# Two layers of cross-attention on one core: layer-1 context products in pairs, two more fill products, another order on VectorE

## The chip, the cores and the metric

The kernel runs on one core of one Trainium2 chip. The metric is the device time of one execution in microseconds (us); lower is better.

## The reference

Eight batches go through two layers. Layer 0 has 256 queries of 128 features against 512 context rows of 64 features, with the softmax over the queries (axis 1), a residual and a layer norm. Layer 1 has those 256 rows as queries against the same context, with the usual softmax, an output matrix and a residual.

```python
q = einsum('bte,ef->btf', emb, Wq) + bq          # layer 0
k = einsum('bml,le->bme', latent, Wk) + bk
v = einsum('bml,le->bme', latent, Wv) + bv
w = softmax(einsum('bte,bme->btm', q, k) / sqrt(E), axis=1)
x = einsum('btm,bme->bte', w, v) + emb
x = (x - mean(x)) * rsqrt(var(x) + EPS) * gamma + beta
Q, K, V = x @ Wq1 + bq1, ctx @ Wk1 + bk1, ctx @ Wv1 + bv1   # layer 1
weights = softmax(Q @ K^T * HIDDEN_DIM ** -0.5, axis=-1)
return x + (weights @ V) @ Wo + bo
```

## The kernel before

All loops are written out in Python, per engine and by hand, and the engines meet only in counting semaphores: `wait_ge` on one, `then_inc` on the other. There is no scheduler; what an engine does next is the next line of its block. TensorE's block is a loop over `i` from -1 to 12, a round, in which the steps of several batches stand behind one another: batch i's layer-0 scores, batch i-1's layer-0 values, batch i-4's transposed norm and its layer-1 key product, batch i-5's layer-1 scores, batch i-6's context product and batch i-7's output product. ScalarE, VectorE and GpSimd have loops of their own with other offsets; VectorE's `i` is one ahead of TensorE's.

The names of layer 0: `mm_g0` folds the queries with the keys' weights (L382), `mm_s0` makes the scores in two halves (L411, L412; batch 0 in L395), `max0` takes the maximum (VectorE, L759), `exp0` the exponentials (ScalarE, L619, L621), `divide_ctx` scales the context (GpSimd, L273), `mm_rT` multiplies both (L511), `copy_rT` brings that to SBUF (VectorE, L849), `mm_y` makes the values (L523), `add_x` adds the residual (L786), `variance` (L774, L777), `invert_std` (GpSimd, L283 to L289) and `norm` (halves on VectorE, L834, and ScalarE, L654) are the layer norm.

The names of layer 1: `mm_ynT` transposes the norm (L425), `copy_ynT` brings it to SBUF (ScalarE, L669), `mm_g1` makes the key product g1 (L432), `round_g1` (ScalarE, L631) and `low_g1` (VectorE, L752) split it in a rounded part and a remainder, `repeat_g1` casts the rounded part a second time into the other 64 partitions (VectorE, L853), and `mm_s1` makes the scores from them (L445, L446). Then `max1` (L792), `exp1` (ScalarE, L639), `mm_w1T`, four transposes of the weights for each of two halves of the queries (L459), with a copy of each half, on ScalarE (L646) and on VectorE (L805). `mm_r1T` is the context product (L477): four products of 64 columns, which go in turn to the lower and the upper 64 partitions of one bank; `copy_r1T` brings it to SBUF (ScalarE, L675). `mm_out` is the output product (L535) and `write_out` divides by the softmax's sum and adds the residual (VectorE, L815). The last batch has `mm_r1T_7`, `mm_out_7` and `write_out_7` in halves (L490, L501, L825).

The context reaches the scores as two rounded parts: VectorE rounds it by a cast from SBUF to SBUF (`round_cT_h1`, L843, batches 0 to 5), and GpSimd subtracts that from the context (`low_cT`, L264), a tensor of 64 x 512.

One bank of PSUM, `bank7`, serves three tensors in turn: g0 (all of it must be read before r1T may use the bank, so `mm_r1T` waits for `g0_l`), then r1T and the output product, which share the same half of it. Batch 5's pair is in a bank of the layer-0 scores. So `mm_r1T` of a batch waits until the batch before is written (`o_ready`).

`keep_busy` makes products of a zero tile with itself, whose result nobody reads (L347); `WARM` holds how many stand at the start, after the first weights' products, and after batch 0's `mm_g0`.

Of the kernel before, what the change touches and what calls it, by code (L numbers as in the profile page):

```python
# [30 lines left out]
P = 128  # L31
# [24 lines left out]
WARM = (10, 1, 1)  # L56
# [6 lines left out]
def build(nc, xT, xr, ctxT, ctx, packA, packB, wv0, residual, out):  # L63
    es = ExitStack()
    with es:
# [83 lines left out]
        R1T_5, OUT_5 = S0A[:, 0:T], S0A[:, 0:T].rearrange("p (n e) -> p n e", n=NT)  # L149
# [106 lines left out]
        def _(pool):  # L256
# [34 lines left out]
            def residual1(b):  # L291
# [8 lines left out]
                if b >= 2:  # L300
                    pool.wait_ge(o_ready, b - 1)
                pool.tensor_tensor(x1b[:, i], x1g[:, i], bias_bc[:, None, :].to_broadcast([P, NT, E]), ALU.add).then_inc(x1b_ready, 1)  # L302
# [38 lines left out]
        def _(pe):  # L341
# [120 lines left out]
            def mm_r1T(b):  # L462

                pe.wait_ge(w1T_ready[0], b + 1)
                pe.wait_ge(w1T_ready[1], b + 1)
                pe.wait_ge(c_in[load_of(b)], 16)
                if b == 5:
                    pe.wait_ge(w0_ready[0], B)
                else:
                    if b >= 1:  # L470
                        pe.wait_ge(o_ready, b if b < 6 else 5)
                    pe.wait_ge(g0_l, B - FP)
                if b >= 1:
                    pe.wait_ge(r1T_ready, b)
                for c in range(NM):
                    half = slice(L * (c % 2), L * (c % 2 + 1))
                    last = t.matmul((R1T_5 if b == 5 else R1T)[half], ctx_sb[:, b, c, 0:L], w1T[:, b % 2, c],  # L477
                                    start=(c < 2), stop=(c >= 2))
                last.then_inc(r1T_mm, 1)

            def mm_r1T_7(n):

                pe.wait_ge(w1T_ready[n], B)
                if n == 1:
                    pe.wait_ge(o_ready, 6)
                else:
                    pe.wait_ge(w0_ready[1], B)
# [38 lines left out]
            def mm_out(b):  # L526
                pe.wait_ge(r1T_ready, b + 1)
                if b == 0:
                    pe.wait_ge(prep_act, 3)
                if b != 5:  # L530
                    pe.wait_ge(g0_l, B - FP)
                    if b >= 1:
                        pe.wait_ge(o_ready, b if b < 6 else 5)
                for n in range(NT):
                    last = t.matmul((OUT_5 if b == 5 else OUT)[:, n], r1T[:, b % 2, n * P:(n + 1) * P], Wvo[:, :], start=True, stop=True)  # L535
# [11 lines left out]
            for i in range(-1, B + 5):  # L547
# [25 lines left out]
                if_batch(mm_r1T, i - 6)  # L573
# [13 lines left out]
        def _(act):  # L587
# [83 lines left out]
            def copy_r1T(b):  # L671
                act.wait_ge(r1T_mm, b + 1)
                if b >= 2:
                    act.wait_ge(out_mm, b - 1)
                a.activation(r1T[:, b % 2], R1T_5 if b == 5 else R1T, ACT.Copy).then_inc(r1T_ready, 1)  # L675
# [11 lines left out]
            for i in range(-3, B + 4):  # L687
# [7 lines left out]
                if_batch(copy_r1T, i - 5)  # L695
# [17 lines left out]
        def _(dve):  # L713
# [80 lines left out]
            def invert_z1(b):  # L794
                for n in range(NT):
                    dve.wait_ge(w1_ready[n], b + 1)
                if b >= 2:
                    dve.wait_ge(o_ready, b - 1)
                v.reciprocal(rz1[:, b % 2], z1[:, b % 2]).then_inc(rz1_ready, 1)
# [7 lines left out]
            def write_out(b):  # L807

                dve.wait_ge(out_mm, b + 1)
# [4 lines left out]
                for n in range(NT):  # L814
                    last = v.scalar_tensor_tensor(out=o_sb[:, b % 2, n], in0=(OUT_5 if b == 5 else OUT)[:, n], scalar=rz1[:, b % 2, n:n + 1],  # L815
                                                  in1=x1b[:, b % 2, n], op0=ALU.mult, op1=ALU.add)
                last.then_inc(o_ready, 1)

            def write_out_7(n):
# [6 lines left out]
                                       in1=x1b[:, 1, n], op0=ALU.mult, op1=ALU.add).then_inc(o_7_ready[n], 1)  # L826
# [121 lines left out]
```

## Time and profile before

| | us |
|---|---|
| median of 3 runs | 77.65 |
| lowest and highest run | 77.62 and 78.21 |
| the profiled execution | 77.79 |
| its span, first to last instruction | 76.0 |
| TensorE products busy (432) | 70.2 (92%) |
| VectorE busy (180) | 60.1 (79%) |
| ScalarE busy (161) | 55.8 (73%) |
| GpSimd busy (84) | 44.1 (58%) |

The profile is one execution. Its span leaves out what lies around the first and the last instruction, here 1.8 us. In the rows, PE is TensorE, DVE VectorE, ACT ScalarE, POOL GpSimd. An operand reads out<-in with the program's names, without buffer numbers; a product in f32 is two records. The duration of a record holds its latency, so records that follow each other overlap, and the distance of their starts is the pace. A bracket gives the idle time ahead of an instruction, if there was any to speak of, and what ended it.

### The profile page before, as it was taken

Reading aid. Unit: us, or ns where it says so; the run is one execution under the profiler, and the core shown is the slowest. Engines: PE = TensorE matmul, PEld = TensorE weight load, DVE = VectorE, ACT = ScalarE, POOL = GpSimd, SP = SyncE. Lnnn points to the kernel's source line nnn. Section 1 sums busy time; section 2 is a strip of 40 time slices with the busy share of each in tenths; the row PEclk is TensorE's granted clock in tenths of the full one; section 3 lists DMA queues with packets and bytes.
Section 4 is the critical chain, followed back from the end, with each engine's and each line's share of the span. In section 5 each row is a group of like instructions: output and inputs, shape, how many; then the busy total and the mean of one; then the engine's idle time right before and its main releaser. Section 6 shows DMA issues by size and latency. Waiting matters only on the chain.

```text
span 76.0 us, 1717 instructions
## 1 busy us (share of the span) xinstructions
PE 70.2 (92%) x432; PEld 51.6 (68%) x432; DVE 60.1 (79%) x180; ACT 55.8 (73%) x161; POOL 44.1 (58%) x84
## 2 busy tenths in 40 slices
PE   4999699999979989999999999999997999999970
PEld 3858465969648749698479857956964859486940
DVE  4458759499998999999959995975979878797640
ACT  3326999999999958999995985673376595939420
POOL 5948358477989868986981827536533770510200
DMA  0988899999632050000000020020020020100222
GB/s 11 239 236 255 211 263 330 226 270 292 230 73 82 6 132 4 0 0 0 9 0 0 0 69 0 0 73 1 9 63 6 0 73 0 47 22 0 69 76 70
DMA packets 5943, 6.55 MB, mean 86 GB/s; under 512 B 621, under 2 KB 4526, under 8 KB 5934
## 3 DMA queue, kind: packets, MB, share of 16 engines
q1 hardware_dynamic: 5550, 5.72, 27.2%
q0 software_dynamic: 160, 0.52, 2.8%
q10 hardware_dynamic: 224, 0.20, 1.0%
q8 instruction: 4, 0.07, 0.3%
q14 instruction: 5, 0.04, 0.2%
HBM read 5.39 MB, written 1.05 MB: 85 GB/s over the span
## 4 chain that ended last, share of the span: by engine, by line
PE 71%; DVE 9%; ACT 7%; issue 4%; DMA 4%; SPq 1%; DVEq 0%
PE WT L511 12%; PE WT L459 9%; PE bank L477 7%; PE S L445 6%; PE S L446 5%; PE WT L523 5%; PE bank L382 4%; PE bank L432 4%; DMA xT_sb<-in_xT 4%; PE bank L535 4%; PE S L411 3%; PE S L412 3%; PE bank L425 3%; ACT w L619 2%; DVE stats L774 2%
## 5 line engine op out<-in xcount | busy, mean ns | idle before, releaser
L511 PE MATMUL WT<-w,ctxz 128*65 128x256 f32 x64 | 15.3, 381 | 0.0
L759 DVE TENSOR_REDUCE nmax<-S 128x2 f32<-128x512 f32 x16 | 10.9, 684 | 1.4 <-PE S L412 1.2
L511 PEld LDWEIGHTS WT<-w,ctxz 128*65 128x65 f32 x64 | 8.5, 137 | 5.2 <-issue 1.2
L273 POOL TENSOR_TENSOR ctxz<-ctx_sb,rz 128x130 f32<-128x130 f32 x16 | 6.8, 423 | 8.3 <-DVE rz L766 8.1
L646 ACT ACTIVATE w1T<-WT 128x512 f32<-128x512 f32 x8 | 4.8, 596 | 8.6 <-PE WT L459 8.6
L792 DVE TENSOR_REDUCE nmax<-S 128x1 f32<-128x512 f32 x16 | 10.8, 677 | 0.2 <-PE S L446 0.2
L639 ACT ACTIVATE w<-S,nmax 128x512 f32<-128x512 f32 x16 | 11.0, 687 | 0.0
L264 POOL TENSOR_TENSOR cT_hl<-ctxT_sb,cT_h 64x512 fp32r<-64x512 f32 x8 | 10.1, 1267 | 1.5 <-DVE cT_h L843 1.5
L302 POOL TENSOR_TENSOR x1b<-x1g,bias_bc 128x256 f32<-128x256 f32 x8 | 5.8, 728 | 8.8 <-DVE o_sb L815 8.5
L459 PE MATMUL WT<-ident,w 128*128 128x128 f32 x64 | 9.7, 276 | 0.0
L459 PEld LDWEIGHTS WT<-ident,w 128*128 128x128 f32 x64 | 7.6, 140 | 3.0 <-issue 1.5
L411 PE MATMUL S<-g_hh,cT_hl 128*128 128x256 f32 x28 | 8.7, 333 | 0.9 <-ACT w L621 0.7
L445 PE MATMUL S<-cT_hl,g_hh 128*128 128x512 f32 x16 | 7.8, 486 | 0.7 <-DVE g_hh L853 0.7
L619 ACT ACTIVATE w<-S,nmax 128x256 f32<-128x256 f32 x16 | 7.5, 472 | 0.4 <-DVE nmax L759 0.2
L621 ACT ACTIVATE w<-S,nmax 128x256 f32<-128x256 f32 x16 | 7.5, 471 | 0.0
L412 PE MATMUL S<-g_lq,cT_h 97*128 97x256 f32 x28 | 7.4, 283 | 0.0
L411 PEld LDWEIGHTS S<-g_hh,cT_hl 128*128 128x128 f32 x28 | 5.3, 190 | 2.2 <-ACT w L621 2.0
L477 PE MATMUL bank<-w1T,ctx_sb 128*64 128x256 f32 x48 | 6.5, 391 | 0.0
L446 PE MATMUL S<-cT_h,g_lq 97*128 97x512 f32 x16 | 6.4, 398 | 0.0
L805 DVE COPY w1T<-WT 128x512 f32<-128x512 f32 x8 | 5.4, 676 | 0.8 <-PE WT L459 0.8
L298 POOL TENSOR_TENSOR x1g<-yn,res_sb 128x256 f32<-128x256 f32 x8 | 5.9, 738 | 0.0
L286 POOL TENSOR_TENSOR rstd<-var_eps,halves 128x2 f32<-128x2 f32 x8 | 5.9, 736 | 0.0
(99 smaller groups left out, 160.1 us busy)
## 6 DMA issues: line engine op xcount, KB each, us to landing
out<-o_sb SPq DMA_DIRECT2D x7, 128.0 KB, 1.8
ctx_sb<-in_ctx SPq DMA_DIRECT2D x4, 130.0 KB, 3.8
ctx_sb<-in_ctx SPq DMA_DIRECT2D x2, 260.0 KB, 6.9
xT_sb<-in_xT SPq DMA_DIRECT2D x4, 128.0 KB, 3.4
x_sb<-in_xr SPq DMA_DIRECT2D x4, 128.0 KB, 3.7
xT_sb<-in_xT SPq DMA_DIRECT2D x2, 256.0 KB, 5.9
ctxT_sb<-in_ctxT SPq DMA_DIRECT2D x2, 256.0 KB, 6.2
x_sb<-in_xr SPq DMA_DIRECT2D x2, 256.0 KB, 7.0
```

The lines of the kernel that those rows point to most:

```text
L264: pool.tensor_tensor(cT_hl[0:L, b], ctxT_sb[0:L, b * M:(b + 1) * M], cT_h1[0:L, b].bitcast(F32), ALU.subtract).then_inc(cT_ready, 1)
L411: t.matmul(S0[:, c], cT_hl[:, b, c * P:(c + 1) * P], g0_hh[:, b % 2], start=True, stop=False)
L412: last = t.matmul(S0[:, c], cT_h1[:, b, c * P:(c + 1) * P], g0_lq[:, b % 2], start=False, stop=True)
L445: t.matmul(S1[:, n], g1_hh[:, b % 2, n * P:(n + 1) * P], cT_hl[:, b], start=True, stop=False)
L446: t.matmul(S1[:, n], g1_lq[:, b % 2, n * P:(n + 1) * P], cT_h1[:, b], start=False, stop=True).then_inc(s1_mm[n], 1)
L459: last = t.transpose(WT[:, n, c], w1[:, b % 2, n, c * P:(c + 1) * P], ident[:, :])
L477: last = t.matmul((R1T_5 if b == 5 else R1T)[half], ctx_sb[:, b, c, 0:L], w1T[:, b % 2, c], start=(c < 2), stop=(c >= 2))
L511: last = t.matmul(RT, ctxz[:, b % 2, c], w0[:, b % 2, c], start=(c == 0), stop=(c == NM - 1))
L619: a.activation(w0[:, b % 2, 2 * h], S0[:, 2 * h], ACT.Exp, bias=nmax0[:, b % 2, 2 * h:2 * h + 1], accum_out=z0[:, b % 2, 2 * h:2 * h + 1])
L639: a.activation(w1[:, b % 2, n], S1[:, n], ACT.Exp, bias=nmax1[:, b % 2, n:n + 1], accum_out=z1[:, b % 2, n:n + 1]).then_inc(w1_ready[n], 1)
L759: v.tensor_reduce(nmax0[:, b % 2, 2 * h:2 * h + 2], S0[:, 2 * h:2 * h + 2], AX.X, ALU.max, negate=True).then_inc(nmax0_ready[h], 1)
L792: v.tensor_reduce(nmax1[:, b % 2, n:n + 1], S1[:, n], AX.X, ALU.max, negate=True).then_inc(nmax1_ready[n], 1)
```

## The change

The context products of batches 0 and 1, 2 and 3, 4 and 5 are made in one go in rounds 7, 9 and 11, where each round from 6 to 11 had one; the two results stand beside each other in `bank7`, and one copy takes both. Batch 6's, in round 12, goes to the bank of the layer-0 scores where batch 5's went. The output products come a round later than before, those of batches 4 and 5 both in round 12, and write into their own halves of the bank; `write_out` follows them. `x1b` has four buffers in place of two and `rz1` three. Of the fill products the middle number goes from 1 to 3. On VectorE, `repeat_g1` stands ahead of `variance`, and the cast of batch 5's context moves up from the end of pass 4 to the place ahead of the second `max0`.

```diff
-WARM = (10, 1, 1)
+WARM = (10, 3, 1)
...
-        rz1 = sb("rz1", [P, 2, NT])
+        rz1 = sb("rz1", [P, 3, NT])
...
-        x1b = sb("x1b", [P, 2, NT, E])
+        x1b = sb("x1b", [P, 4, NT, E])
...
+        R1T_PAIR = bank7.rearrange("p (a t) -> p a t", a=2)
+        OUTS = bank7.rearrange("p (a n e) -> p a n e", a=2, n=NT)
+        R1T_6 = S0A[:, 0:T]
...
-                if b >= 2:
-                    pool.wait_ge(o_ready, b - 1)
+                if b >= 4:
+                    pool.wait_ge(o_ready, b - 3)
...
+            def mm_r1T_pair(b):
+
+                for n in range(NT):
+                    pe.wait_ge(w1T_ready[n], b + 2)
                 pe.wait_ge(c_in[load_of(b)], 16)
+                pe.wait_ge(c_in[load_of(b + 1)], 16)
+                pe.wait_ge(g0_l, B - FP)
+                if b >= 2:
+                    pe.wait_ge(o_ready, b)
+                    pe.wait_ge(r1T_ready, b // 2)
+                for k in (b, b + 1):
+                    for c in range(NM):
+                        half = slice(L * (c % 2), L * (c % 2 + 1))
+                        last = t.matmul(R1T_PAIR[half, k % 2], ctx_sb[:, k, c, 0:L], w1T[:, k % 2, c], start=(c < 2), stop=(c >= 2))
+                    last.then_inc(r1T_mm, 1)
...
             def mm_out(b):
-                pe.wait_ge(r1T_ready, b + 1)
+                pe.wait_ge(r1T_ready, b // 2 + 1)
...
+                if b >= 1:
+                    pe.wait_ge(o_ready, 4 if b == 5 else b)
+                for n in range(NT):
+                    last = t.matmul(OUTS[:, b % 2, n], r1T[:, b % 2, n * P:(n + 1) * P], Wvo[:, :], start=True, stop=True)
...
                 if i < B + 4:
-                    if_batch(mm_out, i - 7)
+                    if_batch(mm_out, i - 8)
                 if_batch(mm_s1, i - 5, 0)
                 if i == B + 4:
+                    mm_out(4)
                     mm_out(5)
...
-                if_batch(mm_r1T, i - 6)
+                if i in (7, 9, 11):
+                    mm_r1T_pair(i - 7)
+                if i == B + 4:
+                    mm_r1T_6()
...
+            def copy_r1T_pair(b):
+                act.wait_ge(r1T_mm, b + 2)
+                if b >= 2:
+                    act.wait_ge(out_mm, b)
+                a.activation(r1T.rearrange("p a t -> p (a t)"), bank7[:, :], ACT.Copy).then_inc(r1T_ready, 1)
...
-                if_batch(copy_r1T, i - 5)
+                if i in (6, 8, 10):
+                    copy_r1T_pair(i - 6)
+                if i == 11:
+                    copy_r1T_6()
...
             for i in range(-1, B + 6):
+                if_batch(repeat_g1, i - 6)
                 if_batch(variance, i - 4)
-                if_batch(repeat_g1, i - 6)
...
                 if i < B + 5:
-                    if_batch(write_out, i - 8)
+                    if_batch(write_out, i - 9)
                 if i > 1:
                     if_batch(low_g0, i)
+                if i == 4:
+                    round_cT_h1(5)
...
-                if_early(round_cT_h1, i + 1)
+                if i < 4:
+                    if_early(round_cT_h1, i + 1)
```

TensorE from the scores of round 10 to the first scores of round 11, before; L477 is the context product (of batch 4, in row 147), L459 the transposes, L445 and L446 the scores:

```order
141 L459 MATMUL WT<-ident,w 128x128 x4
142 L425 MATMUL bank<-ident,yn 128x128 x2
143 L535 MATMUL bank<-Wvo,r1T 128x128 x2
144 L445 MATMUL S<-cT_hl,g_hh 128x512
145 L446 MATMUL S<-cT_h,g_lq 128x512
146 L432 MATMUL bank<-ynT,W 97x256
147 L477 MATMUL bank<-w1T,ctx_sb 64x256 x4
148 L459 MATMUL WT<-ident,w 128x128 x4
149 L445 MATMUL S<-cT_hl,g_hh 128x512
```

The same place in the changed kernel, where L461, L427, L542, L447, L448 and L434 are those steps:

```order
138 L461 MATMUL WT<-ident,w 128x128 x4
139 L427 MATMUL bank<-ident,yn 128x128 x2
140 L542 MATMUL bank<-Wvo,r1T 128x128 x2
141 L447 MATMUL S<-cT_hl,g_hh 128x512
142 L448 MATMUL S<-cT_h,g_lq 128x512
143 L434 MATMUL bank<-ynT,W 97x256
144 L461 MATMUL WT<-ident,w 128x128 x4
145 L447 MATMUL S<-cT_hl,g_hh 128x512
```

The context product has left this place; between g1 (L434) and the next scores only the four transposes are left.

TensorE at the end of round 11 and in round 12, before:

```order
156 L432 MATMUL bank<-ynT,W 97x256
157 L477 MATMUL S<-w1T,ctx_sb 64x256 x4
158 L459 MATMUL WT<-ident,w 128x128 x4
159 L445 MATMUL S<-cT_hl,g_hh 128x512
160 L446 MATMUL S<-cT_h,g_lq 128x512
161 L459 MATMUL WT<-ident,w 128x128 x4
162 L445 MATMUL S<-cT_hl,g_hh 128x512
163 L446 MATMUL S<-cT_h,g_lq 128x512
164 L535 MATMUL S<-Wvo,r1T 128x128 x2
165 L477 MATMUL bank<-w1T,ctx_sb 64x256 x4
166 L459 MATMUL WT<-ident,w 128x128 x8
```

And in the changed kernel, where L477 in row 153 is the pair of batches 4 and 5 and L487 batch 6's product:

```order
152 L434 MATMUL bank<-ynT,W 97x256
153 L477 MATMUL bank<-w1T,ctx_sb 64x256 x8
154 L461 MATMUL WT<-ident,w 128x128 x4
155 L447 MATMUL S<-cT_hl,g_hh 128x512
156 L448 MATMUL S<-cT_h,g_lq 128x512
157 L461 MATMUL WT<-ident,w 128x128 x4
158 L447 MATMUL S<-cT_hl,g_hh 128x512
159 L448 MATMUL S<-cT_h,g_lq 128x512
160 L542 MATMUL bank<-Wvo,r1T 128x128 x4
161 L487 MATMUL S<-w1T,ctx_sb 64x256 x4
162 L461 MATMUL WT<-ident,w 128x128 x8
```

Four products more stand between g1 and the scores, and two output products (x4, two batches) where there was one.

VectorE, around the variance of batch 3 and the repetition of batch 1's g1 (L752 is `low_g1`, L853 `repeat_g1`, L849 the copy of rT), before:

```order
67 L786 TENSOR_TENSOR y<-WT,x_sb 128x256
68 L766 RECIPROCAL rz<-z 128x2
69 L752 SCALAR_TENSOR_TENSOR g_lq<-bank,bg,g_hh 97x256
70 L774 BN_STATS stats<-y 128x6 x2
71 L777 BN_AGGR mv<-stats 128x2 x2
72 L853 CAST g_hh<-g_hh 64x256
73 L849 COPY rT<-WT 65x256
```

And in the changed kernel (L771, L872, L793, L796, L868):

```order
67 L805 TENSOR_TENSOR y<-WT,x_sb 128x256
68 L785 RECIPROCAL rz<-z 128x2
69 L771 SCALAR_TENSOR_TENSOR g_lq<-bank,bg,g_hh 97x256
70 L872 CAST g_hh<-g_hh 64x256
71 L793 BN_STATS stats<-y 128x6 x2
72 L796 BN_AGGR mv<-stats 128x2 x2
73 L868 COPY rT<-WT 65x256
```

The cast stands ahead of the variance, in every pass that has both.

## Rows read from the trace of the kernel before

**Rows 1.** The chain of waits: start us, us, what.

```profile
11.82 0.46 ACT w L621 x2
...
26.46 0.49 DVE stats L774 x2
...
57.42 0.47 DVE stats L774 x2
...
58.48 0.50 PE S L445
```

**Rows 2.** Timeline, rounds 9 to 12: start, us, engine, line, operation, [idle before <-releaser].

```profile
57.33 0.66 PE L459 MATMUL WT<-ident,w 128*128 128x128 f32 x4
...
62.34 0.66 PE L459 MATMUL WT<-ident,w 128*128 128x128 f32 x4
...
62.45 0.29 DVE L853 CAST g_hh<-g_hh 64x256 fp32r<-64x256 f32 x1
...
62.79 0.50 PE L445 MATMUL S<-cT_hl,g_hh 128*128 128x512 f32 x1
...
67.10 0.51 PE L445 MATMUL S<-cT_hl,g_hh 128*128 128x512 f32 x1
...
68.58 0.61 PE L535 MATMUL S<-Wvo,r1T 128*128 128x128 f32 x4
...
70.83 0.69 DVE L805 COPY w1T<-WT 128x512 f32<-128x512 f32 x1 [0.84 <-PE WT L459]
```

**Rows 3.** Timeline of TensorE: the ends of round 5 and of round 6.

```profile
30.03 0.60 PE L432 MATMUL bank<-ynT,W 128*97 128x256 f32 x2
...
32.19 0.60 PE L459 MATMUL WT<-ident,w 128*128 128x128 f32 x4
...
36.06 0.60 PE L432 MATMUL bank<-ynT,W 128*97 128x256 f32 x2
...
39.38 0.60 PE L459 MATMUL WT<-ident,w 128*128 128x128 f32 x4
```

**Rows 4.** The page's costliest groups: busy, mean ns of one, idle before, releaser.

```profile
L646 ACT ACTIVATE w1T<-WT 128x512 f32<-128x512 f32 x8 | 4.8, 596 | 8.6 <-PE WT L459 8.6
```

**Rows 5.** Line 843 (ns min/median/max), and the timeline from 19 to 21 us.

```profile
L843 DVE CAST cT_h<-ctxT_sb x6: 398/409/1059, 4.8 to 20.3; 64x512 fp32r<-64x512 f32 x6
...
19.27 0.40 POOL L273 TENSOR_TENSOR ctxz<-ctx_sb,rz 128x130 f32<-128x130 f32 x1
...
19.33 0.69 DVE L759 TENSOR_REDUCE nmax<-S 128x2 f32<-128x512 f32 x1
...
19.63 1.27 POOL L264 TENSOR_TENSOR cT_hl<-ctxT_sb,cT_h 64x512 fp32r<-64x512 f32 x1
...
20.34 0.85 DVE L843 CAST cT_h<-ctxT_sb 64x512 fp32r<-64x512 f32 x1
```

**Rows 6.** Timeline of GpSimd, VectorE and TensorE, 30 to 41 us.

```profile
30.87 1.27 POOL L264 TENSOR_TENSOR cT_hl<-ctxT_sb,cT_h 64x512 fp32r<-64x512 f32 x1
...
31.74 0.47 DVE L774 BATCH_NORM_STATS2 stats<-y 128x6 f32<-128x128 f32 x2
...
32.77 0.42 DVE L849 COPY rT<-WT 65x256 f32<-65x256 f32 x1
...
36.72 1.27 POOL L264 TENSOR_TENSOR cT_hl<-ctxT_sb,cT_h 64x512 fp32r<-64x512 f32 x1
...
39.58 0.42 DVE L849 COPY rT<-WT 65x256 f32<-65x256 f32 x1 [0.85 <-PE WT L511]
...
40.30 0.60 PE L459 MATMUL WT<-ident,w 128*128 128x128 f32 x4
```

**Rows 7.** Timeline of TensorE, 1 to 9 us.

```profile
1.05 2.31 PE L347 MATMUL S<-warm 128*128 128x256 bf16 x10 [1.05 <-DVE warm L717]
...
4.20 1.17 PE L382 MATMUL bank<-xT_sb,W 128*97 128x256 f32 x2
...
8.08 0.60 PE L382 MATMUL bank<-xT_sb,W 128*97 128x256 f32 x2
```

More of the change, by code:

```diff
@@ L460, in mm_w1T, with mm_r1T_6 @@
                 last.then_inc(w1T_mm[n], 1)
-            def mm_r1T(b):
-                pe.wait_ge(w1T_ready[0], b + 1)
-                pe.wait_ge(w1T_ready[1], b + 1)
+            def mm_r1T_pair(b):
+                for n in range(NT):
+                    pe.wait_ge(w1T_ready[n], b + 2)
                 pe.wait_ge(c_in[load_of(b)], 16)
[L467 to L474, printed above, removed]
+                pe.wait_ge(c_in[load_of(b + 1)], 16)
[8 more added lines that the diff above has]
+                    last.then_inc(r1T_mm, 1)
+            def mm_r1T_6():
+                for n in range(NT):
+                    pe.wait_ge(w1T_ready[n], 7)
+                pe.wait_ge(c_in[load_of(6)], 16)
+                pe.wait_ge(w0_ready[0], B)
                 for c in range(NM):
                     half = slice(L * (c % 2), L * (c % 2 + 1))
-                    last = t.matmul((R1T_5 if b == 5 else R1T)[half], ctx_sb[:, b, c, 0:L], w1T[:, b % 2, c],
-                                    start=(c < 2), stop=(c >= 2))
+                    last = t.matmul(R1T_6[half], ctx_sb[:, 6, c, 0:L], w1T[:, 0, c], start=(c < 2), stop=(c >= 2))
                 last.then_inc(r1T_mm, 1)
@@ L669, in copy_ynT, with copy_r1T_6 @@
                 a.activation(ynT[:, b % 2], YNT, ACT.Copy).then_inc(ynT_ready, 1)
-            def copy_r1T(b):
-                act.wait_ge(r1T_mm, b + 1)
+            def copy_r1T_pair(b):
+                act.wait_ge(r1T_mm, b + 2)
                 if b >= 2:
-                    act.wait_ge(out_mm, b - 1)
-                a.activation(r1T[:, b % 2], R1T_5 if b == 5 else R1T, ACT.Copy).then_inc(r1T_ready, 1)
+                    act.wait_ge(out_mm, b)
+                a.activation(r1T.rearrange("p a t -> p (a t)"), bank7[:, :], ACT.Copy).then_inc(r1T_ready, 1)
+            def copy_r1T_6():
+                act.wait_ge(r1T_mm, 7)
+                act.wait_ge(out_mm, 5)
+                a.activation(r1T[:, 0], R1T_6, ACT.Copy).then_inc(r1T_ready, 1)
             def copy_r1T_7(n):
@@ L796, in invert_z1 @@
                     dve.wait_ge(w1_ready[n], b + 1)
-                if b >= 2:
-                    dve.wait_ge(o_ready, b - 1)
-                v.reciprocal(rz1[:, b % 2], z1[:, b % 2]).then_inc(rz1_ready, 1)
+                if b >= 3:
+                    dve.wait_ge(o_ready, b - 2)
+                v.reciprocal(rz1[:, b % 3], z1[:, b % 2]).then_inc(rz1_ready, 1)
             def copy_w1T(b):
@@ L807, in write_out @@
             def write_out(b):
-                dve.wait_ge(out_mm, b + 1)
+                dve.wait_ge(out_mm, 6 if b == 4 else b + 1)
                 dve.wait_ge(x1b_ready, b + 1)
@@ L814, in write_out @@
                 for n in range(NT):
-                    last = v.scalar_tensor_tensor(out=o_sb[:, b % 2, n], in0=(OUT_5 if b == 5 else OUT)[:, n], scalar=rz1[:, b % 2, n:n + 1],
-                                                  in1=x1b[:, b % 2, n], op0=ALU.mult, op1=ALU.add)
+                    last = v.scalar_tensor_tensor(out=o_sb[:, b % 2, n], in0=OUTS[:, b % 2, n], scalar=rz1[:, b % 3, n:n + 1],
+                                                  in1=x1b[:, b % 4, n], op0=ALU.mult, op1=ALU.add)
                 last.then_inc(o_ready, 1)
```

15 lines of the change are left out of this document (5 added, 10 removed).

## The prediction

> **What bounds the kernel now.** I read the chain of waits first, in order of time, and then, for each stretch, the timeline of the engine that it names. Round i below is pass i of TensorE's loop. The reader is to see three stretches. Up to 25 us the chain runs mostly over ScalarE's exponentials, which follow on one another; from 26.46 us VectorE carries it, by variance and what is queued behind it [rows 1]. From 28 us until round 9 the chain lies on TensorE, product behind product. Then comes the only long wait of the second half: in round 9 TensorE has ended its four transposes, begun at 57.33 us, and the scores of layer 1 start at 58.48, because VectorE does a variance (57.42) ahead of the repetition that these scores need [rows 1, 2]. Rounds 10 and 11 show a loop that closes on itself: scores at 58.48, 62.79 and 67.10, 4.31 us apart both times, each 0.05 us behind the end of the repetition (62.45 + 0.29) [rows 1, 2]. The loop goes through the transposes, ScalarE's copies, the layer-1 key product g1, its rounding, and VectorE. TensorE's context product r1T and four transposes happen to fill the wait in it. So work that leaves TensorE shortens the rounds up to 9, not round 10; work that comes to TensorE lengthens rounds 9, 11 and 12.
>
> **The change, part by part.** The profiled execution took 77.79 us (span 76.0, and 1.8 around it), 0.14 above the median of 77.65. The sum is made on its rows and the difference added to the median.
>
> Context products. One stage costs more than its products. In round 5, which has none, TensorE goes from g1 at 30.03 to the transposes at 32.19: ten records in 2.16 us, 0.216 each. Round 6 has the stage between and takes from 36.06 to 39.38, 3.32 us. So a stage is 1.16 us, while its eight records, which run side by side in two halves, are four steps of 0.216, or 0.86 [rows 3]. The other 0.30 us is spent going into the half-width products and out of them. The trace shows no two stages behind one another. Bounds: a pair is 1.16 + 0.86 = 2.02 us if the 0.30 is paid once, 2.32 if twice. I take 2.02, since within the stage the records keep the step. The output product is four records of half the columns, 4 x 0.11 = 0.45 us (0.61 with the latency of the last) [rows 2].
>
> What becomes of TensorE, round by round, if nothing else ends last: round 6 loses its stage (-1.16). Round 7 loses an output product and has a pair for a stage (-0.45 + 0.86), which makes -0.75. Round 8 loses its stage: -1.91. Round 9 has a pair for a stage, so its transposes come at 57.33 - 1.91 + 0.86 = 56.28, and four steps later, at 56.73, the next scores can start, where they started at 58.48. The repetition no longer stands behind the variance; in the variance's place it would end at 57.42 + 0.32 - 1.91, about 55.9. So TensorE ends last, and the lead is 1.75 us. Round 10 has no stage now, and gains nothing by it: its loop of 4.31 us stays, with TensorE idle for about 1.2 us where the stage was. The scores come at 61.04. Round 11 has the pair of batches 4 and 5, which the loop cannot hide: transposes came 62.34 - 58.48 = 3.86 after the scores, now 0.86 later, and the scores follow 0.45 after them, at 61.04 + 3.86 + 0.86 + 0.45 = 66.21, where they came at 67.10 [rows 2]. Round 12 makes two output products and batch 6's stage where it made one and that stage: +0.45. VectorE's last copy, which waits for TensorE, goes from 70.83 to 70.39 [rows 2], and the last products, outputs and the store follow it as before. Sum: -0.44 us.
>
> The copies and buffers. Three ScalarE copies of twice the length (0.60 by the row of that shape) stand for six shorter ones. ScalarE sat idle 8.6 us ahead of that very row's copies, waiting for TensorE [rows 4], so the saving is worth nothing, and the longer copy ends well before the output products that read it, a round later. x1b's four buffers take a wait from GpSimd, rz1's three one from VectorE; neither was in the chain. The pair of batches 2 and 3 newly waits for batch 1's output to be written, the pair of 4 and 5 for batch 3's. Behind such a wait all of TensorE is queued, but the write follows an output product that stands three steps ahead in the same round.
>
> Repetition ahead of variance. VectorE's work is the same, and in round 9 the pair covers what the exchange would have gained. Its price lies earlier, in rounds 6 and 7, and comes from GpSimd. When VectorE casts SBUF to SBUF while GpSimd's long subtraction (1.27 us) runs, the cast does not end until 0.29 us after it: 20.34 + 0.85 = 21.19, against 19.63 + 1.27 = 20.90; undisturbed it takes 0.40 [rows 5]. The repetition is such a cast. Today it comes after the variance and misses the subtraction. Variance and repetition fill the time from 31.74 to the copy of rT at 32.77, 1.03 us; 0.29 and a gap of 0.03 are the repetition, 0.71 the variance [rows 2, 6]. Moved up, the cast is issued at 31.74, while the subtraction begun at 30.87 runs to 32.14; as the variance comes later, GpSimd's work behind it slips by some 0.25 (an estimate, below the 0.32 of the repetition), to 32.39. The cast then ends at 32.68 and the copy starts 0.71 later, at 33.39: 0.62 late. In round 7 the same again. There VectorE was free at 39.58 - 0.85 = 38.73; the cast comes up 1.03 before that and 0.62 late, at 38.32; the subtraction ends at 36.72 + 1.27 + 0.6 = 38.6, the cast at 38.9, and the copy of rT starts at 39.6, where it started at 39.58 after 0.85 us of idle time [rows 6]. That idle time is what round 6's gain would have used. The transposes that need this copy came at 40.30 and could come 1.16 sooner; with the copy (0.42) ended at 40.02, they come 0.28 sooner. Price: +0.88. Bounds: 0, if this cast is not held up, and 0.88. I take 0.88, the nearest row being a cast beside that same subtraction.
>
> The early cast. The cast of batch 5 moves ahead of the reduction at 19.33 [rows 5], in the stretch that ScalarE bounds. That row shows no idle time ahead of it, so the cast comes up at most some 0.15 earlier, near 19.2, and of its 0.40 up to 0.3 falls on the reduction; the exponentials wait for the reduction, but also for ScalarE's own queue. What stands behind the cast (variance, the norm) comes sooner and brings TensorE's first transposes of yn forward, but not ScalarE. Bounds: -0.1 and +0.3; I take +0.05, since two queues share the delay. A worse end is a rival below.
>
> Fills. Two more, of at most 2.31 / 10 = 0.23 each [rows 7]. They stand ahead of the x product at 4.20, which waits for its load, so most of their time falls into that wait; what is left moves the product and, behind it, ScalarE's exponentials [rows 1]. Bounds 0 and 0.46; I take 0.10.
>
> Sum: -0.44 + 0.88 + 0.05 + 0.10 = +0.59, or 78.38 in place of 77.79; from the median 78.24, say 78.2.
>
> **The rivals.**
> No collision: the repetition's cast runs beside the subtraction. For it: it is half as long as the casts in the row. Against it: the same operation on the same engine. Then 77.65 - 0.44 + 0.15 = 77.4.
>
> The clock comes sooner. The granted clock reads 1.000 for the whole span, but at 4.20 two records of the x product take 1.17 us and at 8.08 the same two take 0.60 [rows 7]: the pace of 1.2 and of 2.4 GHz, with the rise between. TensorE stood idle just ahead of 4.20, and the fills close that gap; if the rise then comes before the x products, they take half: some 0.6 less ahead of ScalarE's first exponential. The Trainium skill, "TensorE: Matmul & The Clock Gate", section "What's actually happening", says that the slow clock is the default and that activity releases it, which speaks for this; no row here shows that the gap delayed it. Time: 78.2 - 0.6 = 77.6, and with no collision 76.8.
>
> The pair pays the 0.30 twice. All three pairs stand where TensorE ends last: 78.2 + 0.9 = 79.1, slower.
>
> Slower by the early cast: if it loses its turn to GpSimd's queue. There the division at 19.27 and the subtraction at 19.63 follow without a gap [rows 5]. If the cast gets in only behind the subtraction, at 20.90, the reduction starts at about 21.1 in place of 19.33, and ScalarE's queue, which bounds that stretch, is up to 1.8 late: 80.0. It decides if the cast comes up after 19.27. The Trainium skill, "SBUF — State Buffer", section "Who interferes with whom", says that whichever of VectorE and GpSimd issues first holds their common port for the whole instruction, and the other blocks. By that rule the cast, if up before 19.27, goes ahead of the division, and this rival falls; by the same rule the collision in rounds 6 and 7 stands. The held-up cast above agrees with it; no row shows two waiting at once.
>
> **How the numbers follow.** Collision, the forecast: 0.42, at 78.2. No collision: 0.27, at 77.4. Clock sooner: 0.13, at 77.6 or 76.8. Pair pays twice: 0.10, at 79.1. Cast loses its turn: 0.08, at 80.0. About 1%, 0.78 us, is what can be told from no change: 76.87 and 78.43 are the bounds. Faster by more takes a quarter of no collision (0.07), most of the clock (0.08) and 0.03 of the forecast: 0.18. Slower takes a quarter of the forecast (0.10) and most of the last two (0.14): 0.24. Within 1%: 0.58. The range 77.0 to 79.1 leaves out the lost turn and the clock with no collision.
>
> **What would show it.** Right: one run of sixteen context records per pair taking about 2.0 us; TensorE idle for over 1 us in round 10 and not in 9; scores of rounds 10, 11 and 12 at intervals of 4.3 and 5.2; two repetition casts of 0.6 us and more in place of 0.29. Wrong: casts of 0.29 throughout and a copy of rT near 38.7; a round 10 shorter than 4.2 us; a reduction near 21 us; x products at full clock before 6 us.

## The result

The changed kernel is 0.6% slower: its median is 78.42 us, that of the kernel before, in the same rounds, 77.99, and their ratio is 1.0062, with a 95% interval of 1.0036 to 1.0087. The medians, here and below, are of all runs, of which some, here four of the kernel before's (79.82 to 81.45 us), fell in a slower state, while the ratios and intervals leave those runs out. The profiled execution took 78.44 us (span 76.6, granted clock 1.000). The lines of the functions move: L445 is now L447, L459 is L461, L849 is L868, L853 is L872, GpSimd's L264 is L266.

The chain of waits of the changed kernel, in the stretch where it leaves TensorE:

```profile
59.74 0.51 PE bank L434 x2
60.25 0.03 issue
60.28 0.57 ACT g_hh L642
60.85 0.02 issue
60.87 0.49 DVE g_lq L771
61.37 0.02 issue
61.39 0.74 DVE g_hh L872
62.14 0.04 issue
62.18 0.50 PE S L447
```

In [rows 1] the chain left TensorE at 57.42, for variance. That is gone. What TensorE waits for now, one round later, is the repetition itself: the cast that took 0.29 us [rows 2] takes 0.74. The timeline of GpSimd, VectorE and TensorE, rounds 9 to 12, shows what lies beside it:

```profile
55.15 1.95 PE L477 MATMUL bank<-w1T,ctx_sb 128*64 128x256 f32 x16
...
57.44 0.48 PE L447 MATMUL S<-cT_hl,g_hh 128*128 128x512 f32 x1
...
61.25 0.72 POOL L304 TENSOR_TENSOR x1b<-x1g,bias_bc 128x256 f32<-128x256 f32 x1
...
61.39 0.73 DVE L872 CAST g_hh<-g_hh 64x256 fp32r<-64x256 f32 x1
...
62.18 0.50 PE L447 MATMUL S<-cT_hl,g_hh 128*128 128x512 f32 x1 [1.29 <-DVE g_hh L872]
...
64.92 1.95 PE L477 MATMUL bank<-w1T,ctx_sb 128*64 128x256 f32 x16
...
67.21 0.48 PE L447 MATMUL S<-cT_hl,g_hh 128*128 128x512 f32 x1
...
71.38 0.69 DVE L824 COPY w1T<-WT 128x512 f32<-128x512 f32 x1 [0.47 <-PE WT L461]
```

The scores that end rounds 9, 10 and 11 come at 57.44, 62.18 and 67.21, where they came at 58.48, 62.79 and 67.10 [rows 2]. A lead of 1.04 us at the end of round 9 is 0.61 a round later and gone after two. The cast falls on GpSimd's add of the residual (61.25 to 61.97) and ends 0.15 after it. The same engines in rounds 5 to 7, to set beside [rows 6]:

```profile
26.32 0.42 POOL L275 TENSOR_TENSOR ctxz<-ctx_sb,rz 128x130 f32<-128x130 f32 x1
26.46 0.43 DVE L872 CAST g_hh<-g_hh 64x256 fp32r<-64x256 f32 x1
...
31.15 1.27 POOL L266 TENSOR_TENSOR cT_hl<-ctxT_sb,cT_h 64x512 fp32r<-64x512 f32 x1
32.00 0.56 DVE L872 CAST g_hh<-g_hh 64x256 fp32r<-64x256 f32 x1
...
33.22 0.40 DVE L868 COPY rT<-WT 65x256 f32<-65x256 f32 x1
...
37.14 1.26 POOL L266 TENSOR_TENSOR cT_hl<-ctxT_sb,cT_h 64x512 fp32r<-64x512 f32 x1
38.20 0.35 DVE L872 CAST g_hh<-g_hh 64x256 fp32r<-64x256 f32 x1
...
39.20 0.40 DVE L868 COPY rT<-WT 65x256 f32<-65x256 f32 x1
...
39.70 0.63 PE L461 MATMUL WT<-ident,w 128*128 128x128 f32 x4
```

Both forecast collisions are there, and smaller than forecast: 0.56 and 0.35 us in place of 0.29. A third was not forecast: the cast of batch 0 at 26.46 meets GpSimd's division of the context and takes 0.43.

**A measure for small differences.** Runs of one kernel lie up to 1 us apart (the changed one from 77.86 to 78.93), and part of that arises before 8 us. The timelines of TensorE in two kernels with the same three fills, the changed one and the one with variance first (below):

```profile
5.44 1.06 PE L384 MATMUL bank<-xT_sb,W 128*97 128x256 f32 x2
...
7.65 0.69 DVE L778 TENSOR_REDUCE nmax<-S 128x2 f32<-128x512 f32 x1
```

```profile
5.43 0.60 PE L384 MATMUL bank<-xT_sb,W 128*97 128x256 f32 x2
...
7.23 1.48 DVE L778 TENSOR_REDUCE nmax<-S 128x2 f32<-128x512 f32 x2
```

The same two records take 1.06 us in one and 0.60 in the other, the paces of 1.2 and 2.4 GHz by their length alone (the granted clock reads 1.00 in both), and the first reduction starts 0.42 us apart. So I compare kernels by a stretch that leaves the start out: from VectorE's reduction of batch 3 at 17.96 in the kernel before (18.15 in the changed one) to the end of the write of batch 6 (72.32 and 72.93). The expectations below call these batch 4 and the last write; the numbers are these. All of the table is worked out from starts and ends in the timelines, in us after the start of the stretch; a round ends with the start of the scores that open the next.

| kernel | start | end of round 5 | 9 | 10 | 11 | end of stretch |
|---|---|---|---|---|---|---|
| before | 17.96 | 15.93 | 40.52 | 44.83 | 49.14 | 54.36 |
| changed | 18.15 | 16.00 | 39.29 | 44.03 | 49.06 | 54.78 |
| variance first | 17.86 | 15.77 | 38.96 | 43.31 | 48.34 | 54.06 |
| fewer fills | 17.89 | 15.99 | 39.30 | 44.05 | 49.08 | 54.80 |
| add held | 18.02 | 15.86 | 39.15 | 43.43 | 48.46 | 54.18 |
| cast late | 17.71 | 16.01 | 39.30 | 44.04 | 49.07 | 54.78 |
| before, with the swap | 17.71 | 16.04 | 40.03 | 44.71 | 49.01 | 54.23 |
| singles | 17.71 | 15.86 | 39.15 | 43.44 | 47.75 | 53.50 |
| singles, variance first | 18.01 | 15.80 | 38.98 | 43.28 | 47.58 | 53.32 |
| the same, fewer fills | 17.91 | 15.79 | 38.98 | 43.27 | 47.57 | 53.31 |
| singles, swap from pass 9 | 18.15 | 15.82 | 38.94 | 43.24 | 47.54 | 53.27 |

Three kernels that differ in fills and early cast alone agree to 0.02 us over the stretch, while their starts differ by 0.44. So it holds differences that the runs' times blur. Each is one profile, though, and up to round 5 an execution can still win or lose 0.14: the changed kernel and the one with the add held are the same up to round 10 and stand that far apart at the end of round 5. From there on kernels with the same instructions agree to 0.03.

### The profile page after: what moved, and what is told of

Read it like the earlier page. It is cut to its first block, busy times and chain, and to the rows that moved or that the text cites. A ratio compares the mean times of both kernels' runs of the same rounds, so it can differ in the third digit from the quotient of the medians.

```text
span 76.6 us, 1706 instructions
## 1 busy us (share of the span) xinstructions
PE 69.9 (91%) x434; PEld 52.0 (68%) x434; DVE 60.8 (79%) x180; ACT 55.7 (73%) x158; POOL 43.7 (57%) x84
## 4 chain that ended last, share of the span: by engine, by line
PE 66%; ACT 16%; DVE 9%; issue 5%; DVEq 0%; ACTq 0%
PE WT L461 10%; PE WT L520 9%; PE bank L477 7%; PE S L447 5%; PE S L448 5%; PE S L349 4%; PE bank L434 4%; PE bank L542 4%; ACT w L632 4%; ACT w L630 4%; PE WT L532 3%; PE bank L384 3%; ACT cT_hl L670 3%; DVE nmax L778 3%; ACT g_hh L622 2%
## 5 line engine op out<-in xcount | busy, mean ns | idle before, releaser
L266 POOL TENSOR_TENSOR cT_hl<-ctxT_sb,cT_h 64x512 fp32r<-64x512 f32 x8 | 10.1, 1264 | 1.5 <-DVE cT_h L862 1.5
L461 PEld LDWEIGHTS WT<-ident,w 128*128 128x128 f32 x64 | 7.4, 141 | 3.7 <-issue 2.1
L461 PE MATMUL WT<-ident,w 128*128 128x128 f32 x64 | 9.8, 277 | 0.1
L447 PE MATMUL S<-cT_hl,g_hh 128*128 128x512 f32 x16 | 7.8, 486 | 1.3 <-DVE g_hh L872 1.3
L448 PE MATMUL S<-cT_h,g_lq 97*128 97x512 f32 x16 | 6.4, 398 | 0.0
L285 POOL TENSOR_SCALAR var_eps<-mv 128x2 f32<-128x2 f32 x8 | 1.6, 196 | 8.2 <-DVE mv L796 8.1
L477 PE MATMUL bank<-w1T,ctx_sb 128*64 128x256 f32 x48 | 5.8, 385 | 0.0
```

The costliest lines, as they stand in the source:

```text
L266: pool.tensor_tensor(cT_hl[0:L, b], ctxT_sb[0:L, b * M:(b + 1) * M], cT_h1[0:L, b].bitcast(F32), ALU.subtract).then_inc(cT_ready, 1)
L447: t.matmul(S1[:, n], g1_hh[:, b % 2, n * P:(n + 1) * P], cT_hl[:, b], start=True, stop=False)
L448: t.matmul(S1[:, n], g1_lq[:, b % 2, n * P:(n + 1) * P], cT_h1[:, b], start=False, stop=True).then_inc(s1_mm[n], 1)
L461: last = t.transpose(WT[:, n, c], w1[:, b % 2, n, c * P:(c + 1) * P], ident[:, :])
L477: last = t.matmul(R1T_PAIR[half, k % 2], ctx_sb[:, k, c, 0:L], w1T[:, k % 2, c], start=(c < 2), stop=(c >= 2))
```

## The experiments

Theory after the first reading: the pairs gain, the swap (repetition ahead of variance) loses by casts that meet GpSimd, in rounds 6 and 7 and, through x1b's four buffers, in round 10. Rivals: the pairs themselves lose, or fills or early cast do.

**Variance first.** The changed kernel with the swap undone.

```diff
-                if_batch(repeat_g1, i - 6)
                 if_batch(variance, i - 4)
+                if_batch(repeat_g1, i - 6)
```

> The changed kernel with the old VectorE order: variance ahead of the repetition of g1, all else as changed. Theory (the two casts that lie beside GpSimd's 1.27 us subtractions, 0.56 us at 32.00 and 0.35 us at 38.20, cost the chain about 0.3 to 0.4 us): the casts of rounds 6 and 7 are 0.29 us again, the copy of rT of batch 4 ends sooner than 39.20, and the run is 0.3 to 0.4 us faster than the changed kernel, about 1.001 of the kernel before; the cast at 61.39 stays long (0.73 us), as no variance stands in that pass. Rival (the swap takes round 9's wait for the variance away, and that is worth more than the collisions): the wait of 0.8 us before the transposes of round 9 comes back and the run is 0.2 to 0.5 us slower than the changed kernel, 1.009 to 1.013.

77.28 us; ratio to before 0.9949 (0.9910 to 0.9988). The stretch is 0.72 us shorter than changed, twice what the theory said. The casts of rounds 6 and 7 are 0.29 again, that of batch 0 too, and 0.33 us is won by the end of round 9, of which 0.23 by the end of round 5. The rest, 0.39, is won in round 10, where the theory expected nothing. Timeline of that round:

```profile
60.24 0.73 POOL L304 TENSOR_TENSOR x1b<-x1g,bias_bc 128x256 f32<-128x256 f32 x1
...
60.78 0.34 DVE L872 CAST g_hh<-g_hh 64x256 fp32r<-64x256 f32 x1
...
61.17 0.50 PE L447 MATMUL S<-cT_hl,g_hh 128*128 128x512 f32 x1 [0.90 <-DVE g_hh L872]
```

The freed add still lies beside the cast, but only its last 0.19 us. From the start of the stretch the cast comes 0.32 sooner than in the changed kernel (42.92 against 43.24), the add 0.72 sooner (42.38 against 43.10), as GpSimd's chain of norm and residual begins with variance. The timeline of GpSimd shows where that chain starts, in the changed kernel and then with variance first:

```profile
57.48 0.24 POOL L285 TENSOR_SCALAR var_eps<-mv 128x2 f32<-128x2 f32 x1 [2.20 <-DVE mv L796]
```

```profile
56.42 0.28 POOL L285 TENSOR_SCALAR var_eps<-mv 128x2 f32<-128x2 f32 x1 [2.15 <-DVE mv L796]
```

Both times GpSimd waits for the variance, and from there to the add it runs one step after another without waiting for another engine. Counted from the start of the stretch this is 39.33 and 38.56, so in the changed kernel it is 0.77 late. So the swap itself puts add and cast on one another.

**The add held.** In the changed kernel GpSimd's add of batch 6 waits for batch 6's repetition.

```diff
                     pool.wait_ge(o_ready, b - 3)
+                if b == 6:
+                    pool.wait_ge(g1_ready, 7)
```

> The changed kernel in which GpSimd's add of the residual of batch 6 waits for the repetition of g1 of batch 6, so that the two no longer lie side by side at 61.4. Theory (that add, set free by the four buffers, stretches the cast from 0.29 to 0.73 us and round 10's loop from 4.31 to 4.74 us): the cast is 0.29 us again, the interval of the scores in round 10 is 4.3 us, and the run is 0.35 to 0.45 us faster than the changed kernel, 1.000 to 1.002 of the kernel before. Rival (round 10 is long because the pair moves what TensorE does there, and the cast only fills a wait): the interval stays at 4.6 to 4.75 us and the time at 1.006.

77.88 us; 0.9993 (0.9945 to 1.0041), by the time alone unclear. Timeline of round 10 (repetition in L874, scores in L449, add in L306):

```profile
57.17 0.48 PE L449 MATMUL S<-cT_hl,g_hh 128*128 128x512 f32 x1
...
61.10 0.29 DVE L874 CAST g_hh<-g_hh 64x256 fp32r<-64x256 f32 x1
...
61.45 0.51 PE L449 MATMUL S<-cT_hl,g_hh 128*128 128x512 f32 x1 [0.85 <-DVE g_hh L874]
61.56 0.80 POOL L306 TENSOR_TENSOR x1b<-x1g,bias_bc 128x256 f32<-128x256 f32 x1 [0.65 <-DVE g_hh L874]
```

The cast is 0.29 us, round 10 takes 4.28 in place of 4.74, and the rival falls. Of the 0.60 that the stretch is shorter 0.46 is this. The other 0.14 was there by the end of round 5: in this profile the cast of batch 0 came up when GpSimd's division had 0.08 us to run, and took 0.29; in the changed kernel's it had 0.28 (26.46 to 26.74), and the cast took 0.43.

**The swap alone**, in the kernel before, profiled twice, as the first profile begins the stretch 2 us late; the table has the second.

```diff
-                if_batch(variance, i - 4)
                 if_batch(repeat_g1, i - 6)
+                if_batch(variance, i - 4)
```

> The kernel before with one edit of the change alone: the repetition of g1 ahead of variance in VectorE's order. Theory now (the swap gains nothing by itself: what it puts beside GpSimd's subtractions in rounds 6 and 7 costs 0.0 to 0.2 us, and its gain, the wait of round 9, belongs to a variance that is waited for only where TensorE is late by the singles of rounds 6 and 8): the casts of rounds 6 and 7 are 0.35 us or more, the wait before the scores of round 9 shrinks from 0.5 us but what TensorE then has to do takes its place, and the run is 0.997 to 1.003 of the kernel before. Rival (the swap is the gain of the change and the pair its loss): 0.4 us or more faster, 0.995 or less.

> The same kernel as the kernel before with the swap alone, for a second profile. Theory (the swap alone trades the wait of round 9 against the collisions of rounds 6 and 7 and one that it makes in round 10): the same stretch as in the kernel before (54.36 us) within 0.25 us, the casts of rounds 6 and 7 at 0.35 us or more. Rival (round 9's wait is all gain): the stretch is 0.4 us or more shorter.

77.92 us, 0.9971 (0.9936 to 1.0007), and 77.61, 0.9958 (0.9923 to 0.9992); the stretch is 0.13 us shorter than before. The theory's numbers hold, the first at its edge, and the rival falls. Round 9's wait goes, and 0.49 us is won there, of which round 10 takes 0.37 back. Its timeline:

```profile
57.74 0.51 PE L445 MATMUL S<-cT_hl,g_hh 128*128 128x512 f32 x1
...
61.49 0.73 POOL L298 TENSOR_TENSOR x1g<-yn,res_sb 128x256 f32<-128x256 f32 x1
61.78 0.58 DVE L853 CAST g_hh<-g_hh 64x256 fp32r<-64x256 f32 x1
...
62.42 0.50 PE L445 MATMUL S<-cT_hl,g_hh 128*128 128x512 f32 x1
```

Here x1b has its two buffers, and still the cast meets GpSimd, in the multiplication this time. The part of my theory that blamed the four buffers falls: the swap brings the collision of round 10, and the buffers decide only which instruction is met.

**Fewer fills.** `WARM = (10, 1, 1)` in the changed kernel.

> The changed kernel with one fill product after the preparation in place of three. Theory (the fills push the first scores and all that follows by about 0.18 us): the first reduction starts near 7.47 and not 7.65, the whole chain moves with it, 0.15 to 0.2 us faster than the changed kernel, 1.004 of the kernel before. Rival (the start is hidden by a later wait, or the fills give back their time by a sooner rise of the clock): within 0.05 us of the changed kernel, 1.006, or slower.

78.20 us; 1.0028 (0.9995 to 1.0062), against 1.0062 (1.0036 to 1.0087) with the fills: not told apart. Its stretch starts at 17.89 us; the seven profiles with three fills start theirs from 17.71 to 18.15, the four with one from 17.71 to 17.96.

**The cast late.** The cast of batch 5 at the end of VectorE's pass again, as before.

```diff
-                if i == 4:
-                    round_cT_h1(5)
...
-                if i < 4:
-                    if_early(round_cT_h1, i + 1)
+                if_early(round_cT_h1, i + 1)
```

> The changed kernel with the cast of batch 5's context back at the end of VectorE's pass. Theory (the early cast costs the chain about 0.05 us net, as what it delays at 19.3 is partly given back where it stood): within 0.1 us of the changed kernel, 1.005 to 1.007 of the kernel before. Rival (the reduction that starts at 19.69 in place of 19.33 passes its whole delay on to ScalarE's chain): 0.15 to 0.25 us faster than the changed kernel, 1.003 to 1.004.

78.15 us; 1.0054 (1.0027 to 1.0081), and the same stretch as changed, 54.78: the theory holds. The equality is a balance, though: with the early cast the first scores of layer 1 come 8.80 us after the start of the stretch (26.95), without it 8.97 (26.68 - 17.71), and the changed kernel loses that 0.17 again where its cast of batch 0 meets the division.

**The pairs alone**: variance first, `WARM = (10, 1, 1)` and the cast late together, so that of the change only pairs and buffers are left. Run twice.

> The kernel before with the pairs and the buffers that go with them alone: variance first, one fill product, the cast of batch 5 late. The stretch is counted from the start of VectorE's first reduction of batch 4 (17.96 in the kernel before, 18.15 in the changed one) to the end of the last write of o_sb (72.32 and 72.93): 54.36 us before, 54.78 changed. Theory (the pairs by themselves gain 0.3 us, what they take from rounds 6 and 8 less what rounds 11 and 12 pay; fills and early cast weigh nothing beside the scatter of the start): the stretch is 54.0 to 54.2 us and the run 0.994 to 0.997 of the kernel before. Rival (the early cast bought some of the gain that the kernel with variance first showed): the stretch is 54.3 us or more, and the ratio 0.998 to 1.001.

> The same kernel as the one with the pairs alone, for a second profile, since the first was taken in a disturbed run. The stretch is again the one from 17.96 to 72.32 in the kernel before (54.36 us). Theory (the pairs alone gain 0.15 us, and the other 0.15 us that the kernel with variance first showed came from the early cast): 54.2 us within 0.06; the first scores of layer 1 come 9.55 to 9.75 us after the start of the stretch, as in the kernel before (9.57), not 9.36 as with the early cast. Rival (the early cast gave nothing, the pairs all of it): 54.06 us and 9.4.

78.16 us, 0.9997 (0.9956 to 1.0038), and 77.62, 0.9962 (0.9932 to 0.9993). Both profiles begin the stretch 2 us late, so it is not had from its start. But before round 6 no kernel here has made a context product, so what the pairs do is seen from the end of round 5. The timelines have the scores that end round 5 and the write of batch 6, in the kernel before and then in the second profile of the pairs alone:

```profile
33.89 0.48 PE L445 MATMUL S<-cT_hl,g_hh 128*128 128x512 f32 x1
...
71.71 0.61 DVE L815 SCALAR_TENSOR_TENSOR o_sb<-bank,rz,x1b 128x128 f32<-128x128 f32 x2 [0.19 <-PE bank L535]
```

```profile
35.78 0.48 PE L447 MATMUL S<-cT_hl,g_hh 128*128 128x512 f32 x1
...
73.45 0.61 DVE L834 SCALAR_TENSOR_TENSOR o_sb<-bank,rz,x1b 128x128 f32<-128x128 f32 x2 [0.25 <-PE bank L542]
```

That is 38.43 us before and 38.28 with the pairs alone; the first profile has 38.29, and variance first has the same (54.06 - 15.77). So the pairs gain 0.14 to 0.15 us, as the second theory said, and not the 0.3 of the first. The other 0.16 us by which variance first is ahead was there at the end of round 5, before any pair. Of its edits only fills and early cast act that soon, and at that point one fill or three makes no difference (15.79 and 15.80 in the table). So it is the early cast's, as far as one profile of the kernel before can show it.

**Singles for batches 4 and 5.** The third pair was forecast as a loss. Here the two are single products again, in rounds 10 and 11, in halves of the layer-0 score banks, with a copy each; the add is held.

```diff
+        R1T_45 = (S0A[:, 0:T], S0B[:, 0:T])
...
-                if i in (7, 9, 11):
+                if i in (7, 9):
                     mm_r1T_pair(i - 7)
+                if i in (10, 11):
+                    mm_r1T_45(i - 6)
```

> The changed kernel with batches 4 and 5 as single products again, in rounds 10 and 11, each in a half of the score banks of layer 0, the pairs of 0 and 1 and of 2 and 3 as changed, and GpSimd's add of batch 6 held back as in the kernel with the held add. Theory (the third pair takes 1.16 us out of round 10, where TensorE waits 0.9 us for VectorE anyway, and puts 2.02 into round 11, where nothing hides it): round 10 stays near 4.35 us, round 11 falls from 5.03 to about 4.3 us, and the run is 0.6 to 0.75 us faster than with the held add alone, 0.990 to 0.992 of the kernel before. Rival (rounds 10 and 11 are bound by ScalarE and VectorE as well, so the products only change places): round 10 grows to 4.8 us or more and the run is within 0.25 us of the one with the held add, 0.996 to 1.000.

76.87 us; 0.9870 (0.9827 to 0.9914), 0.68 us of the stretch shorter than with the add held alone. Round 11 takes 4.31 us in place of 5.03, round 10 stays at 4.29. The rival falls.

With variance first as well, and then with one fill:

> The same as the kernel with single products for batches 4 and 5, with variance ahead of the repetition of g1 as in the kernel before. Theory (with the held add the swap is left with its collisions of rounds 6 and 7 only): 0.0 to 0.2 us faster than with the swap, 0.988 to 0.991 of the kernel before. Rival (the swap hides variance in rounds 8 and 9 and was worth its collisions): 0.2 to 0.5 us slower than with the swap.

> The same as the kernel before it in this list (single products for batches 4 and 5, variance first), with one fill product after the preparation in place of three. Theory now (the two fills add 0.17 us to TensorE's queue ahead of the first scores, but the moment from which a 128x256 product takes 0.38 us in place of 0.63 moves by 0.4 us from one execution to the next and hides it): within 0.15 us, either way. Rival (fills cost their 0.17 us in every execution): 0.15 to 0.25 us faster in the median. Second rival (fills bring the moment forward in most executions): 0.15 to 0.4 us slower in the median.

76.75 us, 0.9853 (0.9817 to 0.9888): 0.18 us of the stretch shorter again. With one fill 77.14, 0.9875 (0.9830 to 0.9921), and the stretch is the same (53.31). Once more the fills show no effect. The windows of rounds 10 and 11 with the add held alone, and under them with singles and variance first (columns: window and length, then busy time and count of TensorE, its loads, VectorE, ScalarE and GpSimd, granted clock, DMA share, GB/s):

```profile
57.17:61.45 4.28, 3.43 (x24) 2.38 (x22) 3.57 (x10) 3.30 (x9) 3.40 (x7) 1.00 0.13 36
61.45:66.48 5.03, 5.03 (x36) 3.45 (x37) 3.72 (x10) 3.21 (x9) 2.22 (x3) 1.00 0.09 26
```

```profile
56.99:61.29 4.30, 4.30 (x32) 2.87 (x30) 3.57 (x10) 3.30 (x9) 3.11 (x6) 1.00 0.12 36
61.29:65.59 4.30, 4.30 (x29) 2.88 (x28) 3.58 (x10) 3.42 (x10) 2.22 (x3) 1.00 0.10 30
```

With the pair TensorE is busy for 3.43 of 4.28 us in round 10 and for all of the 5.03 of round 11; with singles both rounds are full at 4.30, and neither is longer than the loop.

**The swap from pass 9 on**, with singles and the add held: repetition ahead of variance only past the subtractions.

```diff
-                if_batch(repeat_g1, i - 6)
+                if i >= 9:
+                    if_batch(repeat_g1, i - 6)
                 if_batch(variance, i - 4)
+                if i < 9:
+                    if_batch(repeat_g1, i - 6)
```

> The kernel with single products for batches 4 and 5 and the held add, with the repetition ahead of variance from VectorE's pass 9 on alone, and behind it in passes 6 to 8, where GpSimd's subtractions lie. Theory (the swap's price is in its collisions of rounds 6 and 7, and past them TensorE is never without work, so there is nothing for the swap to gain): the stretch from batch 4's first reduction to the last write is 53.3 us within 0.05, as with variance first throughout (53.32), against 53.49 with the swap throughout. Rival (the swap gains in the later rounds what it loses in the early ones): 53.2 us or less. Second rival (it is the later rounds in which it loses): 53.45 us or more.

76.64 us; 0.9835 (0.9793 to 0.9877), stretch 53.27, as the theory said. It isolates rounds 6 and 7: the swap in VectorE's passes 6 to 8 costs 53.50 - 53.27 = 0.23 us, and from pass 9 on it is worth 0.05 at most once TensorE is full. By the median this is the fastest, 1.65% under the kernel before; with variance first throughout the time is the same within the intervals.

## Why the prediction was right in its sum and wrong in its terms

The forecast was +0.59 us; the ratio of the runs comes to +0.48 (0.28 to 0.68), the stretch to +0.42. The sum came near by luck. Measured, the pairs are worth -0.14 in place of -0.44, the early cast -0.16 in place of +0.05, the swap +0.72 in place of +0.88, and the fills show nothing: misses of both signs that met. These terms hold in this order alone. In the kernel before, the swap by itself wins 0.13, as it takes round 9's wait away; beside the pairs, as forecast, that wait is gone already.

*Context products, -0.44.* The size of the pair was right. The chain of waits with variance first, round 6 without a stage and round 7 with a pair:

```profile
36.39 1.73 PE WT L520 x8
...
42.18 1.88 PE bank L477 x16
44.06 1.87 PE WT L520 x8
```

The pair takes 1.88, and the layer-0 products after it 0.14 more than without it: 2.02. Past round 9, where no products of layer 0 (65 columns) follow, a stage is cheaper than the 1.16 forecast: by the windows above 4.30 - 3.43 = 0.87 for a single, 5.03 - 3.43 = 1.60 for a pair, so round 11 grew by 0.72 and not 0.86.

The step that failed here is the lead at the end of round 9. Forecast were 1.75 us; from the end of round 5 variance first gains 1.40. The two rounds that lose their stage give 0.99 (round 6) and 0.97 (round 8), not the stage's 1.16. In round 6 TensorE gets to its transposes before VectorE's copy of rT is done. The timeline with variance first, VectorE's copy and TensorE's weight load:

```profile
38.50 0.42 DVE L868 COPY rT<-WT 65x256 f32<-65x256 f32 x1
...
38.99 0.42 PEld L461 LDWEIGHTS WT<-ident,w 128*128 128x128 f32 x4 [0.17 <-issue]
```

In round 8 the scores (51.40) start 0.05 us behind the end of the repetition, which stands behind the variance; with the swap from pass 9 on, round 8 does give 1.16, though round 9 then takes 0.12 of it back. Past round 9, round 10 costs 0.04, round 11 0.72 and round 12 0.50 (0.45 forecast), which leaves 1.40 - 0.04 - 0.72 - 0.50 = 0.14.

Two of the forecast's signs of being right are weaker than they look. TensorE stood idle for over 1 us in round 10 (1.29) and not in 9, but 0.44 of it is the cast that met the add; with the add held it is 0.85. And the scores that should come 4.3 and 5.2 us apart came 4.74 and 5.03 apart.

*Repetition ahead of variance, +0.88.* The direction was right, the place mostly wrong; this is the other step that failed. It said that the price lies in rounds 6 and 7, and followed GpSimd's slip no further than the subtractions. There the price is 0.23, for two reasons: the cast of round 6 ended 0.14 behind the subtraction (32.56 against 32.42), not 0.29, a figure taken from a cast of twice the size, and the subtraction of round 7 did not slip to 38.6, it ended at 38.40, so that cast lost 0.06 and the transposes came at 39.70, where 40.02 was forecast. What it overlooked is that GpSimd's residual steps start from the late variance too, and meet the repetition of round 10: 0.39 between changed and variance first, 0.46 between changed and held. In all the swap costs 0.72 (54.78 - 54.06), 0.14 of it from the cast of batch 0, which met a division in this profile and in that of fewer fills, and not with the add held or with singles.

*Copies and buffers, nothing.* True with variance first, where round 10 takes 4.35 us with the add free and 4.30 with it held (the latter with singles). Beside the swap the freed add is what the cast of round 10 meets, for 0.46; but with two buffers, in the kernel before with the swap, it met the multiplication, for 0.37.

*Early cast, +0.05.* With variance first it wins 0.16, past the forecast's bound of -0.1; in the changed kernel it shows 0.00, as the cast of batch 0 loses the gain again. The cast took 0.85 us beside the subtraction [rows 5] and takes 0.44 ahead of it, so what stands behind it on VectorE comes sooner. The rival in which it loses its turn fell. Timeline of the changed kernel:

```profile
19.32 0.44 DVE L862 CAST cT_h<-ctxT_sb 64x512 fp32r<-64x512 f32 x1
19.44 0.58 POOL L275 TENSOR_TENSOR ctxz<-ctx_sb,rz 128x130 f32<-128x130 f32 x1
...
19.69 0.67 DVE L778 TENSOR_REDUCE nmax<-S 128x2 f32<-128x512 f32 x1
```

The cast began first and nearly kept its pace (0.44 against 0.40); the division took 0.58 in place of the 0.40 of [rows 5]. That agrees with what the Trainium skill, "SBUF — State Buffer", section "Who interferes with whom", says: of VectorE and GpSimd the one that issues first keeps the common port to the end.

*Fills, +0.10.* Not seen beside a scatter of 0.4 us. The rival with the sooner clock came true in some profiles and not in others, with the same fills: the x products at 5.4 us ran at either pace. In the kernel before, with one fill, they took 1.06 us, and with the swap alone, with that same fill, 0.59; so the fills do not decide it.

*The pair pays the 0.30 twice* fell with the 2.02.

## What to carry to other kernels

Moving work off a full engine helps only where that engine ends last; in a round that closes on a loop, leave as much work as the loop hides (the single of round 10), and pair or delay only what would lengthen a round. When two steps on VectorE change places, follow the later one through everything that waits for it on GpSimd, to the end: the damage here was done four rounds behind the first place. For differences under 1%, compare a stretch of the trace that starts behind the part that scatters.

## What the runs showed of the hardware that was not expected

A cast of 64 x 256 from SBUF to SBUF that starts while a GpSimd instruction has 0.15 us or more to run ends 0.14 or 0.15 us after that instruction, wherever in it the cast came up: 26.89 against 26.74, 32.56 against 32.42, 38.55 against 38.40 and 62.12 against 61.97 in the changed kernel, 61.12 against 60.97 with variance first, 62.36 against 62.22 in the kernel before with the swap. That is half of the 0.29 us that it takes undisturbed; the cast of 64 x 512 in [rows 5], which takes 0.40 undisturbed, ended 0.29 after the subtraction. So its price is what is left of GpSimd's instruction, less some 0.15, and a cast that comes up in the last 0.08 us of it (with the add held) costs nothing. The statistics of the variance, beside the same subtraction, were not held up: two in 0.47 us at 31.74 [rows 6].
